# Last stage of a graph kernel: the clip of a difference as a limit and a masked product, with one TensorE term fewer

## What was changed

The two clips, each written to a tile of its own (`fpos`, `fneg`), become one limit to -10..10 (`flim`) and one product of that with a mask, which is 1 where the difference is no more than infinity and 0 where it is no number (`fnum`). TensorE adds `fh` and `fnum`. The product stands behind the statistics of the batch before, and waits for the limit.

```diff
@@ def last(b, r, k):   (VectorE)
                 dve.wait_ge(f_diff, done(b))
                 after(dve, f_sum, done(b - 2))
-                v.tensor_scalar(fpos[:, q, :], fv[:, q, :], 0.0, 10.0, ALU.max, ALU.min)
-                v.tensor_scalar(fneg[:, q, :], fv[:, q, :], 0.0, -10.0, ALU.min, ALU.max).then_inc(f_clip, 1)
+                after(dve, f_clip, done(b - 2))
+                v.tensor_scalar(flim[:, q, :], fv[:, q, :], -10.0, 10.0, ALU.max, ALU.min).then_inc(f_lim, 1)
                 if peeled >= 1:
                     statistics(b - 1, (r - 1) % RING)
+                dve.wait_ge(f_lim, done(b))
+                v.scalar_tensor_tensor(out=fnum[:, q, :], in0=fv[:, q, :], scalar=float("inf"), in1=flim[:, q, :],
+                                       op0=ALU.is_le, op1=ALU.mult).then_inc(f_clip, 1)
                 if peeled >= 2:
                     inverse(b - 2, (r - 2) % RING)
@@ def add_parts(b, r, k):   (TensorE)
                 nc.tensor.matmul(pR[r], ident[:, :], fh[:, r, :], start=True, stop=False).then_inc(f_first, 1)
                 hold(f_clip, done(b))
-                nc.tensor.matmul(pR[r], ident[:, :], fpos[:, r % 2, :], start=False, stop=False)
-                nc.tensor.matmul(pR[r], ident[:, :], fneg[:, r % 2, :], start=False, stop=True).then_inc(f_sum, 1)
+                nc.tensor.matmul(pR[r], ident[:, :], fnum[:, r % 2, :], start=False, stop=True).then_inc(f_sum, 1)
```

More of the change, by code:

```diff
@@ L206, in program @@
         fh, fa, fo = (carve(P, RING, CH * D) for _ in range(3))
-        fv, fpos, fneg = (carve(P, 2, CH * D) for _ in range(3))
+        fv, flim, fnum = (carve(P, 2, CH * D) for _ in range(3))
         fstat, fmv, fscale = carve(P, 2, CH, 6), carve(P, RING, CH, 2), carve(P, RING, 3, CH)
@@ L248, in program @@
         f_in, f_out = sem_ring("f_in"), sem_ring("f_out")
-        f_diff, f_sum, f_stats, f_var, f_sd, f_recip, f_scale, f_done, f_clip, f_first = (
-            sem(n) for n in ("f_diff", "f_sum", "f_stats", "f_var", "f_sd", "f_recip", "f_scale", "f_done", "f_clip", "f_first"))
+        f_diff, f_sum, f_stats, f_var, f_sd, f_recip, f_scale, f_done, f_lim, f_clip, f_first = (
+            sem(n) for n in ("f_diff", "f_sum", "f_stats", "f_var", "f_sd", "f_recip", "f_scale", "f_done", "f_lim", "f_clip", "f_first"))
         block = ctx.enter_context(nc.Block())
```

## The program it belongs to

```python
def _L1_gnn_ref(x, alpha_train, vals, rows, cols):
    ...
    ax = _spmm(vals, rows, cols, x, n)
    ax = alph * _spmm(vals, rows, cols, ax, n)
    f = ax - x
    f = jnp.nan_to_num(f, nan=0.0, posinf=100000.0, neginf=-100000.0)
    return jnp.clip(f, -10.0, 10.0)
...
x = _layernorm(x + _L0_gnn_ref(...), axis=-1)
x = _layernorm(x + _L1_gnn_ref(x, L1_gnn_alpha_train, edge_weight, src, dst), axis=-1)
```

## Baseline

| | before |
|---|---|
| median of three executions | 3345.14 us (3344.98 to 3350.0) |
| the profiled execution, its own time | 3345.53 us |
| its span | 3343.8 us |
| VectorE busy, whole span | 1659.9 us (50%) |
| TensorE matmul busy, whole span | 2292.0 us (69%) |
| share of the chain that ended last, GpSimd | 55% |
| first GpSimd subtraction of the last stage | at 3067.12 us of the span |

### One profiled run, no edit

One profiled execution on the slowest core, in us unless ns is written; L12 is line 12 of the kernel. 1 busy time (PEld: TensorE's weight loads), 2 busy tenths in 40 slices (PEclk: granted clock), 3 DMA queues, 4 the chain that ended last, 5 costly groups with the idle time before them and its releaser, 6 DMA issues.

```text
span 3343.8 us, 50023 instructions
## 1 busy us (share of the span) xinstructions
PE 2292.0 (69%) x12152; PEld 1860.9 (56%) x12152; DVE 1659.9 (50%) x6518; ACT 750.3 (22%) x2065; POOL 2570.2 (77%) x2070
## 2 busy tenths in 40 slices
PE   5767666666765666556563876776777777763998
PEld 4545455554554555555553876676667666761333
DVE  5666666666666444444441532333233333322998
ACT  2434333433443000000000000000000000001999
POOL 7777777777777888888888888888888878886443
PEclk8777777877776555555555977777777777776999
DMA  7666666666665555555554554544454445434987
GB/s 195 201 200 194 194 197 202 194 197 201 200 201 173 107 87 87 89 91 86 87 87 70 138 104 100 109 93 103 100 109 94 101 98 111 96 72 92 295 294 254
DMA packets 410726, 476.86 MB, mean 143 GB/s; under 512 B 164561, under 2 KB 258606, under 8 KB 410674
## 3 DMA queue, kind: packets, MB, share of 16 engines
q1 hardware_dynamic: 216802, 311.68, 31.7%
q0 software_dynamic: 150528, 61.61, 18.9%
q10 hardware_dynamic: 43344, 103.04, 8.0%
HBM read 298.33 MB, written 180.49 MB: 143 GB/s over the span
## 4 chain that ended last, share of the span: by engine, by line
POOL 55%; issue 24%; DMA 10%; DVE 6%; PE 3%; ACT 1%; POOLq 0%; DVEq 0%; ACTq 0%; SPq 0%
POOL early L422 24%; POOL ax L429 14%; POOL axe L429 11%; POOL hd L436 6%; DMA ax<-sums,addi_b 6%; DMA axe<-sums,addi_a 4%; DVE late L855 2%; DVE late L862 1%; PE pD L1008 1%; DVE late L880 1%; DVE late L824 1%; DVE late L881 0%; ACT late L581 0%; PE pB L986 0%; ACT sums L568 0%
## 5 line engine op out<-in xcount | busy, mean ns | idle before, releaser
L422 POOL DMA_INDIRECT early<-in_x,gidx x784 | 802.4, 1023 | 241.5 <-issue 238.4
L429 POOL DMA_INDIRECT ax<-sums,addi_b x392 | 628.7, 1604 | 130.6 <-issue 116.1
L429 POOL DMA_INDIRECT axe<-sums,addi_a x392 | 613.4, 1565 | 119.5 <-issue 109.7
L1008 PE MATMUL pD<-vals,early 128*128 128x64 f32 x1960 | 336.4, 347 | 316.8 <-ACT sums L568 316.8
L1008 PEld LDWEIGHTS pD<-vals,early 128*128 128x128 f32 x1960 | 322.7, 259 | 336.8 <-issue 336.8
L568 ACT ACTIVATE sums<-pD 128x256 f32<-128x256 f32 x196 | 75.3, 384 | 1891.6 <-DMA ax<-sums,addi_b 1137.3
L986 PE MATMUL pB<-ident,middle 128*64 128x128 f32 x3136 | 474.5, 324 | 31.5 <-DMA middle<-axe 31.5
L436 POOL DMA_INDIRECT hd<-hsc,sput x392 | 396.5, 1011 | 124.2 <-issue 107.8
L986 PEld LDWEIGHTS pB<-ident,middle 128*64 128x64 f32 x3136 | 451.1, 169 | 40.9 <-issue 31.7
L824 DVE SCALAR_TENSOR_TENSOR early<-srow,scolf,upto 128x128 f32<-128x128 int32 (+3 forms) x392 | 200.0, 547 | 515.7 <-PE pD L1008 511.9
L1008 PE MATMUL pD<-vals,late 128*128 128x64 f32 x784 | 189.3, 423 | 282.5 <-ACT sums L568 280.9
(11 more groups left out here) (115 smaller groups left out, 3244.2 us busy)
## 6 DMA issues: line engine op xcount, KB each, us to landing
srow<-in_src_row SPq DMA_DIRECT2D x294, 256.0 KB, 4.0
middle<-axe SPq DMA_DIRECT2D x392, 128.0 KB
axe<-zero ACTq DMA_DIRECT2D x96, 512.0 KB
late<-in_xt SPq DMA_DIRECT2D x98, 256.0 KB, 3.6
ax<-zero ACTq DMA_DIRECT2D x98, 256.0 KB
hd<-late SPq DMA_DIRECT2D x98, 256.0 KB
keep<-nf_row SPq DMA_DIRECT2D x196, 128.0 KB, 3.2
late<-hd SPq DMA_DIRECT2D x98, 256.0 KB, 3.1
```

Source lines behind the costliest of these rows:

```text
L422: nc.gpsimd.indirect_dma_start(rows[:, r, g % G, half_row:half_row + D], None, x, at(gidx[:, b * 2 * G + g:b * 2 * G + g + 1])).then_inc(p ...
L429: nc.gpsimd.indirect_dma_start(table_, at(addi[ph][:, col:col + 1]), sums[:, b % 2, g, :], None, compute_op=ALU.add).then_inc(into, 16)
L1008: ins = nc.tensor.matmul(half(pD, q)[:, i * D:(i + 1) * D], lhs, vals[:, q, j * D:(j + 1) * D], start=(j == i), stop=(j == js[-1]))
```

## Measured

Change in run time: +2.1%.

The changed kernel took 3416.24 us (median of four, 3411.58 to 3421.16), the kernel before 3345.49 us beside it (3344.98 to 3350.0): a ratio of 1.0209, with a 95% interval of 1.019 to 1.0227. It is 71 us slower. The profiled execution of the changed kernel took 3418.54 us.

What follows compares the result with a forecast made beforehand. The prediction took a product-matmul-statistics loop of 3.06 us a batch to bound the last stage, against 2.65 us before: 0.41 us more over 98 batches is 40 us, so 3345 + 40 = 3385 us, range 3362 to 3415.

Steps and rivals of the forecast that it cites:

- No engine has room: Last stage: TensorE, VectorE and ScalarE all busy 97% or more; TensorE loses one of three matmuls and no longer binds.
- its own work is 2.83 us a batch: VectorE, last stage: a 430 ns single-source pass becomes a 678 ns two-source pass, 0.25 us more than 2.58 us a batch.
- a loop of 3.06 us: Last stage: product 0.68, handover 0.14, matmul 1.02, handover 0.15, statistics about 1.07 us, before the next batch's product.
- The loop is the longest thing: Last stage: the 3.06 us loop exceeds VectorE's 2.83 us, so VectorE waits on TensorE every step, 0.41 us more a batch.
- TensorE might fall to 1.2 GHz: Last-stage risk: matmul 2.04 us, loop 4.1 us; an eighth to a quarter of batches so adds 12 to 25 us.

## Review

### Why the prediction was wrong

The prediction was 3385 us, with a range of 3362 to 3415 us; measured were 3416.24 us, against 3345.49 us before. The direction was right, by a mechanism that exists, but a second mechanism that the prediction left out set the time. The main cause of the outcome is that the change put the product late in VectorE's step, and the product's end now releases two things: TensorE's matmul, for which the next statistics wait, and GpSimd's subtraction, which holds off a small two-source instruction of VectorE. With the subtraction cut to an eighth the ratio to the kernel before went from 1.0209 to 1.0138, with the second matmul alone cut to an eighth it stayed at 1.0198, and with both cut it was 1.0009.

- **No engine has room, and taking TensorE's third matmul away doesn't help: right.** TensorE's busy share of the stage fell from 100% to 58% and the kernel became slower.
- **VectorE's two-source pass takes 0.68 us in place of 0.43, so its own work is 2.83 us a batch: right in the duration, too high in the sum.** The pass took 673 ns. Yet with subtraction and matmul both cut short, and this pass still in, an undisturbed step was 2.66 us, against 2.57 before, and the kernel took 1.0009 of the time before. The product fills a wait for the statistics to finish: the aggregates come 0.11 us behind the reciprocal and not 0.23. The full cost shows when the product stands ahead of the statistics: 3377.7 us, ratio 1.0114.
- **The new order closes a loop of 3.06 us, from the product over its matmul to the statistics and the next product: right, a little too small.** With the subtraction cut short the statistics waited for the matmul in 97 steps, and the step was 3.13 us. The difference is the matmul, which took 1.10 us where TensorE had been idle before it and 1.02 us where it followed another. By itself the loop explains a ratio of 1.0138, about 46 us of the 71.
- **The loop is the longest thing, so VectorE waits on TensorE in every step: wrong, and this is the step that failed.** In the changed kernel VectorE stood idle for TensorE in 3 steps only, 3.1 us in all. The sum followed the product's end to TensorE alone and put GpSimd at nothing. The product's end also ends GpSimd's wait, as the difference has two buffers only. The subtraction starts about 0.1 us after the product, takes 1.27 us, and VectorE's 8-element instruction with two SBUF inputs (`shift` in the kernel), due 0.5 us after the product, completes only when the subtraction does: 0.82 us in the mean in place of 0.13. That makes the step 3.37 us (eight steps in 26.97 us) and not 3.13. 98 times the 0.24 us is 24 us, and the ratios say the same: 1.0209 less 1.0138, of 3345 us, is 24 us. With one more wait, which moved the subtraction behind the small instruction and left all instructions as they were, that instruction was back at 133 ns. The whole kernel gained nothing clear by it (3408.65 us, ratio 1.0195): in each fourth step the subtraction then held off the limit, for 1.50 us in place of 0.42, and in eleven steps TensorE's clock fell.
- **TensorE might fall to 1.2 GHz: did not happen in the changed kernel.** From 3084 to 3400 us, which is the stage without its first 9 and last 17 us, the granted clock stayed 1.00, with TensorE busy 58%. The upper end of the range, 3415 us, stood for this risk. That the measured time lies only 1 us above it is chance: another term, of 24 us, filled the place.

The sum of the steps comes close to the measured time. In the middle of the stage (3120 to 3320 us) a step took 2.67 us before and 3.37 us after; 98 times 0.70 is 69 us. Measured in the two traces, from the first subtraction to the end, the last stage took 276.7 us before and 342.0 us after, 65 us more: the first eight steps, which took 25.3 us before and 27.8 us after, differ by less than the later ones. The two profiled executions differ by 73 us. The other 8 us lie ahead of the stage, where the two kernels are the same, and no run says what they come from: in the six kernels with unchanged instructions there and other last stages, the first subtraction began between 3063.7 and 3074.8 us, and the changed kernel had the latest. The stage itself took 317.4 us with the subtraction cut, 339.6 us with the matmul cut, and 276.7 us, as before the change, with both.

What this wait is, the Trainium skill states in "SBUF — State Buffer", section "Who interferes with whom": a VectorE instruction with two SBUF inputs contends with a GpSimd instruction that reads SBUF, since its second input comes through the read interface that both share; "Issue order, not op shape, decides who blocks." This case's traces agree on both. VectorE's small two-source instruction took 0.82 us in place of 0.13 beside the subtraction, and 0.13 us when the subtraction was over. With the subtraction moved by one more wait, the later of the two waited: the limit took 1.50 us in place of 0.42 when GpSimd was first, and GpSimd's subtraction up to 1.38 us in place of 1.27 when VectorE was. The last figure is the weaker one, as 0.11 us is less than the 0.26 us for which the two ran at once. The same two figures also agree with the same section's rule that a single-source `tensor_scalar` can contend in a two-port mode. The statistics ran beside the subtraction (1.14 us for the eight, with the product put first) as they did without it (1.15), and so did the aggregates (0.59 us for the eight in the changed kernel, and 0.59 with the subtraction moved away from them).

### What to carry to other kernels

When an instruction moves within an engine's step, follow everything that its end releases, buffers of other engines included, and not only the consumer of its result: here one product moved behind 1.06 us of statistics set both TensorE and GpSimd late. An instruction that is suddenly long and has no idle time before it can still be waiting; compare its mean with the same group of the kernel before, and look for what ends when it ends. To move such a wait to another place in the step isn't to take it away. Where two waits run side by side, taking one away shows only what it is longer by (24 us for the subtraction's, 4 us and within the noise for the matmul's), so test them together as well (67 us).

### What the runs showed of the hardware

- A VectorE instruction held off by GpSimd counts as busy for its wait: the windows view gave VectorE 40.00 us busy of 40.00, while 0.7 us of each 3.37 us step was such a wait.
- TensorE's clock in the kernel with the second matmul cut short was at the lower of its two levels, 1.2 GHz, through the stage, where the full matmuls of the changed kernel had kept 2.4 GHz with 23 of 40 us busy. The windows view of that kernel, and a matmul of 2.04 us (two halves) in its timeline:

```profile
3120.00:3160.00 40.00, 31.14 (x48) 11.72 (x47) 40.00 (x235) 32.83 (x108) 14.86 (x12) 0.50 0.70 235
```

```profile
3201.40 2.04 PE L1031 MATMUL pX<-late,ident 128*128 128x512 f32 x2 [0.20 <-issue]
```

  It cost nothing there, since TensorE was off the path. In the kernel with the subtraction moved by one more wait TensorE fell to the lower level for two matmuls at a time, eleven times (one of them ran for 1.88 us in place of 1.10, after 1.95 us of idle time). Behind other gaps of 1.95 to 1.99 us it stayed at the upper level, with matmuls of 1.10 us. What decides between the two is not shown.
